# Another division of rounding and widening in the down stage of a fused kernel

### What is the reference?

```python
def _act_fake_quant(x, clip_factor):
    scale = sigmoid(clip_factor) * max(abs(x)) / QMAX      # QMAX = 127
    return clip(round(x / scale), -QMAX - 1, QMAX) * scale
...
h = _act_fake_quant(silu(gate) * up, clip_down[0])
return einsum('bsi,hi->bsh', h, _weight_fake_quant(w_down))    # added to x
```

### What was edited?

The list and its order are new, the chunk order of the products too (`chunks`, one order per batch). ScalarE and VectorE have their roundings and widenings written out one by one; GpSimd widens two pieces, (1, 0) and (1, 1), after all of VectorE's roundings. Chunk 5 is multiplied second, for both batches, instead of after the first batch's other chunks. Nine instead of five idle products fill TensorE's wait for the first piece.

```diff
@@ -100,11 +100,16 @@
 
 
 
-    pieces = [(0, 0, 0, "dve", "dve"), (0, 0, 1, "dve", "pool"), (0, 1, None, "act", "act"),
-              (0, 2, None, "dve", "pool"), (0, 3, None, "dve", "dve"), (0, 4, None, "act", "act"),
-              (None, IF, None, "act", "pool"),
-              (1, 0, None, "dve", "dve"), (1, 1, None, "dve", "pool"), (1, 2, None, "act", "act"),
-              (1, 3, None, "dve", "pool"), (1, 4, None, "act", "act")]
+    pieces = [(0, 2, None, "dve", "dve"), (None, IF, None, "dve", "dve"), (0, 0, 0, "act", "act"),
+              (0, 3, None, "act", "dve"), (0, 0, 1, "act", "act"), (0, 4, None, "dve", "act"),
+              (0, 1, None, "act", "act"),
+              (1, 2, None, "dve", "act"), (1, 3, None, "dve", "act"), (1, 0, None, "dve", "pool"),
+              (1, 4, None, "dve", "act"), (1, 1, None, "dve", "pool")]
+    chunks = [[2, IF, 0, 3, 4, 1], [IF, 2, 3, 0, 4, 1]]
+
+    def piece(b, i, h=None):
+
+        return next(q for q in pieces if q[:3] == (b, i, h))
 
     def piece_for(n, i):
 
@@ -621,13 +626,28 @@
                 copy(downT[:, :, c * P:(c + 1) * P],
                      ps[:, down_bank[c], :].bitcast(BF16)[:, 0:IC * P].rearrange("p (i n) -> p i n", i=IC), downT_ready)
             act.wait_ge(ih_ready, 1)
-            for q in pieces:
-                if q[3] == "act":
-                    act.activation(piece_of(hi8, hir, q), piece_of(hid, hidr, q), ACT.Copy,
-                                   scale=col("ih")).then_inc(rounded["act"], 1)
-                if q[4] == "act":
-                    act.wait_ge(rounded[q[3]], rounded_upto(q, q[3]))
-                    copy(piece_of(hq, hqr, q), piece_of(hi8, hir, q), hq_ready["act"])
+
+            def quantise(*which):
+                q = piece(*which)
+                act.activation(piece_of(hi8, hir, q), piece_of(hid, hidr, q), ACT.Copy,
+                               scale=col("ih")).then_inc(rounded["act"], 1)
+
+            def widen(*which):
+                q = piece(*which)
+                act.wait_ge(rounded[q[3]], rounded_upto(q, q[3]))
+                copy(piece_of(hq, hqr, q), piece_of(hi8, hir, q), hq_ready["act"])
+
+            quantise(0, 0, 0)
+            quantise(0, 3)
+            widen(0, 0, 0)
+            quantise(0, 0, 1)
+            widen(0, 0, 1)
+            quantise(0, 1)
+            widen(0, 4)
+            widen(0, 1)
+            widen(1, 2)
+            widen(1, 3)
+            widen(1, 4)
 
         @block.vector
         def _(dve):
@@ -1009,15 +1029,28 @@
                 dve.scalar_tensor_tensor(out=t, in0=ps[:, out_bank(n, c, s), s], scalar=col("dsc", c), in1=t,
                                          op0=ALU.mult, op1=ALU.add).then_inc(yT_ready, 1)
 
-            for q in pieces:
-                if q[3] == "dve":
-                    dve.tensor_scalar(piece_of(hi8, hir, q), piece_of(hid, hidr, q), col("ih"), None,
-                                      ALU.mult).then_inc(rounded["dve"], 1)
-                if q[4] == "dve":
-                    dve.wait_ge(rounded[q[3]], rounded_upto(q, q[3]))
-                    dve.tensor_copy(piece_of(hq, hqr, q), piece_of(hi8, hir, q)).then_inc(hq_ready["dve"], 1)
-                if q == pieces[0]:
-                    link(dve.tensor_scalar(col("dsc", 0, 2), wsc[:, 12:14], col("hs"), None, ALU.mult))
+            def quantise(*which):
+                q = piece(*which)
+                dve.tensor_scalar(piece_of(hi8, hir, q), piece_of(hid, hidr, q), col("ih"), None,
+                                  ALU.mult).then_inc(rounded["dve"], 1)
+
+            def widen(*which):
+                q = piece(*which)
+                dve.wait_ge(rounded[q[3]], rounded_upto(q, q[3]))
+                dve.tensor_copy(piece_of(hq, hqr, q), piece_of(hi8, hir, q)).then_inc(hq_ready["dve"], 1)
+
+            quantise(0, 2)
+            quantise(None, IF)
+            link(dve.tensor_scalar(col("dsc", 0, 2), wsc[:, 12:14], col("hs"), None, ALU.mult))
+            widen(0, 2)
+            widen(None, IF)
+            widen(0, 3)
+            quantise(0, 4)
+            quantise(1, 2)
+            quantise(1, 3)
+            quantise(1, 0)
+            quantise(1, 4)
+            quantise(1, 1)
             for n in range(NH):
                 for c in range(DC):
                     if (n, c) == (NH - 1, DC - 1):
@@ -1106,10 +1139,15 @@
                 pool.tensor_tensor(hidden(u), upc[:, m % 2, :], sil[:, u % 4, :], ALU.mult).then_inc(hid_pool, 1)
             pool.wait_ge(hid_pool, len(POOL_UNITS))
             pool.wait_ge(ih_ready, 1)
-            for q in pieces:
-                if q[4] == "pool":
-                    pool.wait_ge(rounded[q[3]], rounded_upto(q, q[3]))
-                    pool.tensor_copy(piece_of(hq, hqr, q), piece_of(hi8, hir, q)).then_inc(hq_ready["pool"], 1)
+
+            def widen(*which):
+                q = piece(*which)
+                pool.wait_ge(rounded[q[3]], rounded_upto(q, q[3]))
+                pool.tensor_copy(piece_of(hq, hqr, q), piece_of(hi8, hir, q)).then_inc(hq_ready["pool"], 1)
+
+            pool.wait_ge(rounded["dve"], sum(q[3] == "dve" for q in pieces))
+            widen(1, 0)
+            widen(1, 1)
 
 
         @block.tensor
@@ -1499,12 +1537,12 @@
             pe.wait_ge(downT_ready, 1)
             pe.wait_ge(hm_ready, NMAX + 1)
             spread_max(col("hm"), HMAX_BANK).then_inc(hmT_ps, 1)
-            keep_warm(WARM_BANK, 5)
+            keep_warm(WARM_BANK, 9)
 
             awaited = set()
 
             def product(n, c, i, s=slice(0, HALF)):
-                first, last = (0, IF) if n < 2 else (IF, IF - 1)
+                first, last = chunks[n // 2][0], chunks[n // 2][-1]
                 dst, w = ps[:, out_bank(n, c, s), s], slice(c * P, (c + 1) * P)
                 ends = dict(start=(i == first), stop=(i == last))
                 q = piece_for(n, i)
@@ -1527,24 +1565,22 @@
 
             pe.wait_ge(downT_ready, DC)
             pe.wait_ge(*up_read(NU - 1))
-            for i in range(IF):
+            for i in chunks[0]:
                 for n in range(2):
                     for c in range(DC):
                         product(n, c, i)
-            for n in range(2):
-                for c in range(DC):
-                    product(n, c, IF)
-                    product_or_first_half(n + 2, c, IF)
-            for i in range(2):
+                        if i == IF:
+                            product_or_first_half(n + 2, c, IF)
+            for i in chunks[1][1:3]:
                 for n in range(2, NH):
                     for c in range(DC):
                         product_or_first_half(n, c, i)
             for n in range(2, NH):
                 for c in range(DC):
-                    for i in range(2, IF):
+                    for i in chunks[1][3:]:
                         product_or_first_half(n, c, i)
             pe.wait_ge(yT_ready, 1)
-            for i in [IF] + list(range(IF)):
+            for i in chunks[1]:
                 product(NH - 1, DC - 1, i, quarter[1])
```

### What does the profiler show before the change?

How to read it: one execution, slowest core, us unless ns; L and a number is a source line. 1 busy time by engine, 2 the same in 40 slices (tenths; PEclk the granted TensorE clock), 3 DMA queues, 4 the chain that set the end, 5 groups by cost and what they waited for, 6 DMA issues and landing times.

```text
span 211.5 us, 3668 instructions
## 1 busy us (share of the span) xinstructions
PE 202.0 (95%) x1399; PEld 170.2 (80%) x1399; DVE 163.3 (77%) x335; ACT 112.6 (53%) x180; POOL 95.3 (45%) x103
## 2 busy tenths in 40 slices
PE   7999999999999999999999999999999899999694
PEld 2888988899999999999999999999999644434232
DVE  3556787987679579588696886958679699988995
ACT  4458655651246627163291451814508699973970
POOL 3017314422002709049388295693962009673470
PEclk9999999999999999999999999999999999999999
DMA  5999402910000000000101001000000000000028
GB/s 177 343 396 367 160 2 63 335 40 0 3 0 0 3 0 0 3 2 0 37 3 24 10 2 37 3 12 19 3 0 0 2 3 0 2 0 3 0 84 313
DMA packets 12305, 12.96 MB, mean 61 GB/s; under 512 B 3968, under 2 KB 9600, under 8 KB 12288
## 3 DMA queue, kind: packets, MB, share of 16 engines
q1 hardware_dynamic: 12144, 12.72, 18.1%
q10 hardware_dynamic: 144, 0.01, 0.1%
HBM read 9.91 MB, written 2.10 MB: 57 GB/s over the span
## 4 chain that ended last, share of the span: by engine, by line
PE 77%; DVE 16%; ACT 3%; issue 2%; POOL 1%; DVEq 0%; ACTq 0%
PE ps L1136 53%; PE ps L1451 9%; PE ps L1120 3%; PE ps L1304 3%; DVE hi L1014 2%; PE ps L1170 2%; PE ps L1516 2%; PE ps L1356 2%; DVE hmax L971 2%; DVE hq L1018 1%; DVE downT L817 1%; PE ps L1269 1%; PE ps L1275 1%; DVE ctl L643 1%; PE ps L1410 1%
## 5 line engine op out<-in xcount | busy, mean ns | idle before, releaser
L538 ACT ACTIVATE prob<-prob 128x512 f32<-128x512 f32 x32 | 19.8, 620 | 35.4 <-DVE prob L840 35.4
L1136 PE MATMUL ps<-xh,x1h 128*128 128x256 f32 x128 | 36.8, 288 | 0.0
L1084 POOL TENSOR_TENSOR ptl<-prob,pth 128x512 fp32r<-128x512 f32 x16 | 20.3, 1296 | 35.4 <-ACT pth L447 35.4
L1136 PE MATMUL ps<-xh,x1l 128*128 128x256 f32 x128 | 36.1, 282 | 0.0
L1136 PE MATMUL ps<-xl,x1h 128*128 128x256 f32 x128 | 36.1, 282 | 0.0
L1136 PE MATMUL ps<-vh,ptl 128*128 128x258 f32 x112 | 31.6, 282 | 0.0
L817 DVE TENSOR_REDUCE downT<-ps 128x256 f32<-128x1024 f32 x16 | 19.4, 1214 | 10.5 <-PE ps L1136 10.5
L1136 PEld LDWEIGHTS ps<-xl,x1h 128*128 128x128 f32 x128 | 24.4, 191 | 0.1
L1136 PEld LDWEIGHTS ps<-xh,x1h 128*128 128x128 f32 x128 | 24.4, 190 | 0.1
L1136 PEld LDWEIGHTS ps<-xh,x1l 128*128 128x128 f32 x128 | 24.4, 191 | 0.0
L1084 POOL TENSOR_TENSOR ptl<-prob,xh 128x512 fp32r<-128x512 f32 x13 | 16.5, 1297 | 17.2 <-ACT xh L447 17.2
(11 more groups left out here) (226 smaller groups left out, 559.0 us busy)
## 6 DMA issues: line engine op xcount, KB each, us to landing
xTs<-in_x_turned SPq DMA_DIRECT2D x4, 512.0 KB, 8.6
result<-x1T SPq DMA_DIRECT2D x7, 256.0 KB, 2.1
xn<-in_x SPq DMA_DIRECT2D x4, 256.0 KB, 5.3
xn<-in_x SPq DMA_DIRECT2D x2, 512.0 KB, 6.9
wdn<-in_L_ffn_w_down SPq DMA_DIRECT2D x1, 704.0 KB, 7.5
wgn<-in_L_ffn_w_gate SPq DMA_DIRECT2D x1, 640.0 KB, 4.5
wun<-in_L_ffn_w_up SPq DMA_DIRECT2D x1, 640.0 KB, 5.3
a<-in_L_ffn_aux_weight SPq DMA_DIRECT2D x2, 256.0 KB, 4.6
```

What stands on the lines that cost most here:

```text
L538: act.activation(prob[:, 2 * k:2 * k + 2, :], prob[:, 2 * k:2 * k + 2, :], ACT.Exp, scale=ATT_SCALE).then_inc(p_ready, 1)
L1084: pool.tensor_tensor(ptl[:, g % 2, 2 * k:2 * k + 2, :], prob[:, 2 * k:2 * k + 2, :], pth[g % 2][:, 2 * k:2 * k + 2, :].bitcast(F32), ALU.s ...
L1136: last = pe.matmul(dst, a, b, start=(n == 0), stop=(n == len(passes) - 1))
```

### What were the times without the change?

| | |
|---|---|
| profiled execution, its own time | 213.35 us |
| its span | 211.5 us |
| TensorE busy | 202.0 us, 95% |
| VectorE busy | 163.3 us, 77% |
| ScalarE busy | 112.6 us, 53% |
| GpSimd busy | 95.3 us, 45% |
| first rounding of the down stage starts | 195.28 us |
| first product of the down stage starts | 196.37 us |
| last closing starts | 208.56 us |

### What did the forecast say?

TensorE's wait for widened pieces was taken as the bound: last piece at about 205.0 us plus about 2.85 us of products, TensorE ending near 207.8 instead of 208.5 us, tail unchanged, giving 212.6 us, range 212.2 to 213.2.

### What happened to the run time?

Change in run time: -0.49%.

The changed kernel takes 212.25 us (median of 15 runs, 211.77 to 213.15) against 213.21 us (median of 15, 212.56 to 215.26): ratio 0.9951, interval 0.9933 to 0.9969, so by the ratio 1.04 us less (0.66 to 1.43); the medians lie 0.96 us apart. A second comparison on another occasion gave 0.9965 (0.9946 to 0.9984), 0.75 us less (0.34 to 1.15).

What follows compares the result with a forecast made beforehand.

Steps and rivals of the forecast that it cites:

- VectorE's roundings were to end: Eight roundings, three widenings and the scale operation on VectorE, at short durations with overlapping starts: about 7.5 us, rounded at about 202.8 us.
- GpSimd's last piece was to come: GpSimd's two casts after VectorE's roundings, taken at 1.1 us each: last piece at about 205.0 us, 0.6 later than before.
- Products behind it: On TensorE behind GpSimd's pieces: only ten products, three of half width, and the last six, about 2.85 us.
- TensorE's end: End of TensorE's products: near 207.8 us instead of 208.5 us.
- a cap of 1.3 us on the gain: TensorE's products without any wait would end at about 207.2 us, limiting the gain to near 1.3 us.
- the tail behind the last product stays: After TensorE's last product: the time to the kernel's end was taken as unchanged.
- TensorE start 1.2 us later: TensorE's first product at about 197.5 us, because chunk 2 is rounded and widened whole behind chunk 5's rounding.
- slow casts beside the closings: GpSimd's casts take 1.5 us each and VectorE's instructions don't overlap: last piece at 206.5 us, kernel 213.9 us.
- VectorE's freedom from GpSimd: GpSimd starts only after VectorE's roundings, so 1024-column roundings stay near 0.74 us instead of up to 1.53.

### Why was the prediction too small?

The forecast was 212.6 us, 0.6 under the kernel before, with 212.2 as the low end. The first comparison gave 1.04 us of gain (0.66 to 1.43), which is 212.17 us, just below that (its median, 212.25, lies just inside); a second one of the same kernels gave 0.75 (0.34 to 1.15).

**The main cause of the gain: TensorE no longer waits for late pieces, because two things were changed together.** VectorE and ScalarE deliver their pieces ahead of need, and the two pieces left to GpSimd are multiplied last, so that few products stand behind them. In the kernel before, 16 + 6 products, about 4.1 us, began only when a GpSimd cast of 1.50 us had ended. In the changed kernel TensorE's first product starts 2.43 us after the first rounding, 1.34 later than before, but from there to its last product it needs 10.21 us, with no wait of note, against 12.15 before, with waits for pieces all along (1.10 us the longest). So the down stage, from the first rounding to the end of the last closing, took 13.16 us in two profiles against 13.76.

**Neither half alone gained anything that can be measured.** With GpSimd given only two pieces, and those after VectorE's last rounding, in the old chunk order, the kernel took 213.20 us (ratio 0.9998) and its stage 14.08 us: VectorE's roundings were all short, but the same products stood behind GpSimd's pieces, which came 0.32 us later. With only the second batch's order changed, it took 213.24 us (1.0003) and its stage 13.61: the last pieces were too late for the new order. These two edits are near the halves of the change, not equal to them. The closest test is the changed kernel with only the second batch's order put back: it took 213.64 us (1.0018) and its stage 14.35, so the gain was gone. What the earlier place of chunk 5 gives was not tested by itself.

**The steps of the sum, from the first rounding on.** VectorE's roundings were to end after 7.5 us: 7.46 (195.83 to 203.29). GpSimd's last piece was to come after 9.7: 9.70. Products behind it were taken at 2.85 us: 2.94 (205.53 to 208.47). TensorE's end was to come after 12.5: 12.64. The stage's gain of 0.6 came out as summed, but by some luck. The prediction had TensorE wait for the last piece and put its end without any wait near 207.2 us, a cap of 1.3 us on the gain. That cap was too high: TensorE started 2.43 us after the first rounding in place of 2.2, and its products took 10.21 us in place of about 9.7. So its own work, without a wait, ended at 12.64, and GpSimd's last piece came just in time: only a weight load waited for it, 0.29 us, while the products ran on.

**The step that failed: "the tail behind the last product stays".** The prediction took the stage's gain for the kernel's, with only 0.4 us of range on the low side. But the tail, from the end of the last closing to the end of the span, in which the last stores land, went from 2.48 us to 2.35 and 2.37 in two profiles; the closing ahead of it did stay, ending 0.52 us after the last product. From the first rounding to the end of the span the kernel before took 16.25 us and the changed one 15.51 and 15.53, so 0.74 and 0.73 us less, which the intervals of both comparisons hold. With that term the forecast would have been about 212.47 us. A likely reason, not tested by itself, is that the stores crowd less: the first of nine was issued 4.86 us ahead of the last closing's end before, and 5.01 after; with only the second batch's order changed it was 4.71, and the tail 2.62.

What is left of the measured gain, 0.30 us in the first comparison and 0.01 in the second, stays open. The start of the kernel varies by more than that: the first rounding came at 194.57 to 195.83 us in eight profiles of kernels that do the same work up to it, and no run ties a difference there to an edit.

**What was passed over: the clock.** The prediction let TensorE start 1.2 us later and priced only the wait. The nine idle products seem to secure the gain: with five, TensorE idled 1.98 us before the first product in place of 1.12, and seven of ten runs took 213.25 to 214.30 us at a mean granted clock of 0.983 to 0.991, the other three 211.82 to 212.22 at 0.999; with nine, none of 27 runs took over 213.15. Where the clock fell in the seven is not shown.

**The strongest doubt of the prediction, slow casts beside the closings, did not come true.** GpSimd's two casts took 1.04 us each while VectorE closed banks, and the closings' own median went from 0.734 to 0.740 us.

**VectorE's freedom from GpSimd was priced rightly, but is a means.** With four needless casts of GpSimd beside the first roundings of the changed kernel, it took 216.36 us; four VectorE instructions went from 0.75, 0.23, 0.69 and 0.69 us to 1.53, 1.00, 1.48 and 1.52, and TensorE, left idle for 3.46 us, then ran at a granted clock of 0.50. The Trainium skill, page "SBUF — State Buffer", section "Who interferes with whom", says that the port pair the two engines share is locked for a whole instruction, so that the other engine's instruction waits, for copies, casts and scalar operations of VectorE in the modes that use both ports. The trace agrees in the waiting: four casts in 5.43 us, one VectorE instruction delayed by about 0.8 us for each; in which mode VectorE's instructions ran, no row shows. The same section of the Trainium skill says that a VectorE instruction with at most one SBUF input, outside those modes, does not contend; the closings, with one input in PSUM, agree: none took over 0.751 us, those beside GpSimd's casts included.

### What carries over to other kernels?

When an engine delivers late, ask how much work stands behind its last piece, and move engine assignment and consumption order together: here neither paid alone. Roundings that were all short were worth nothing here until the consumer's order matched the arrivals. Ask also what the new schedule does to the stores behind the last product, instead of holding their time fixed. If a better schedule makes TensorE start later, price what it does in the meantime: with fewer idle matmuls, seven of ten runs here were 1.0 to 2.5 us longer.

### What was not expected of the hardware?

Beside GpSimd's casts the delay is per instruction, not per element: a scale operation on 128x2 elements went from 0.23 to 1.00 us, as much added as to a rounding of 1024 columns (0.75 to 1.53).

TensorE's mean granted clock was not the same in every run of one kernel: with five idle products, the profiled run stayed at full clock after 1.98 us of idling (212.22 us), while seven of the ten runs were 1.0 to 2.5 us longer at a lower mean clock, and where it fell in them is not shown. After 3.46 us of idling, in the kernel with GpSimd's needless casts, the granted clock stood at 0.50, its lower level of 1.2 GHz, from 201 to 202 us.
